# Weight casts on GpSimd, scratch stores on ScalarE's queue: a recurrent layer on 8 cores

## The chip, the cores and the metric

One Trainium2 chip; the kernel runs on all 8 of its cores, each with one batch element of the input. The metric is the device time in microseconds of the slowest core, for one execution. All cores run the same program on their own 4096 x 1024 slice.

## The reference

Each core gets x of shape [4096, 1024] (S = 4096, D = 1024, 16 heads of 64). In short:

```
xn = layernorm(x)
mq = xn @ Wq + bq;  mk = xn @ Wk + bk
q_w = softmax over S of (mq @ Wqa + bqa) / 8          # 16 heads
pooled_q = sum over S of q_w * mq, head by head
mqk = mk * pooled_q
k_w = softmax over S of (mqk @ Wka + bka) / 8
pooled_k = sum over S of k_w * mqk
s = (pooled_k * mq) @ Wt + bt + mq
h = square(relu(xn @ W_fc^T));  y = h @ W_proj^T       # 1024 -> 4096 -> 1024
cnt = number of spikes in 5 steps of a leaky threshold unit driven by y
out = x + s * silu(cnt / 5)
```

## The kernel before

The program is written as a plan: each call of `pl.comp` or `pl.dma` appends one instruction to one engine's list, with the waits that follow from what it reads and writes. Each engine executes its list in order. A DMA is issued by SyncE or GpSimd, so a DMA whose wait isn't over holds everything behind it on that engine.

**Start.** Two tiles of x are normalised and transposed (block 0). Then all weights of the main loop are loaded as f32 pieces of 128x512 (256 KB) to staging slots in OB, YS and XF, and cast to bf16 into AM (Wq), WA and WB (Wqa, Wka, pieces of 128x16), AB1 (WfcT) and AB2 (WprojT). `cast_piece` (line 254) does one piece: the load goes to the queue of its slot (four slots of eight on each of GpSimd and SyncE at first, then three of six), and the cast of the piece four before it is put into the plan ahead of it. Casts alternate between VectorE (line 273) and ScalarE (line 272). Both mark the staging half with a key of their own, so that casts of the same half follow each other. The order of the pieces is Wq, Wqa, Wka, then for each quarter q of the 4096 hidden columns the 16 pieces of WfcT and the 16 of WprojT.

**Main loop.** 16 blocks of 256 rows, each with 32 steps j. `p0_hmm(b, j)` multiplies 128 hidden columns (line 486, 8 matmuls), ScalarE applies Relu (line 491), VectorE squares (line 495); `p0_ymm` of three steps before adds to y (line 507, 4 matmuls). Between the steps, small closures ("thunks") are taken from two lists: `pa_q` prepares the next block (layernorm lines 327 to 344, transposes 365 and 369, stores of xn and of the token-major xn 378 and 384, mq = xn @ Wq in lines 397 to 405, the q scores 413 to 420 and their stores 424 and 427), one per step and a second one on even steps below 14; `pending` counts the spikes of the last block (lines 531 and 541) and stores the counts (545), one per odd step. After a block, ScalarE copies y out of PSUM (line 516). In the plan, block 0's mq comes after the startup casts, and so does the loop.

**Tail.** WkT is loaded and cast into AB2 (16 pieces, three slots, all on GpSimd), the stored xn is loaded again to AB1 and AB2 (lines 613 and 618), and a barrier follows. `pool_phase("q")` does the softmax over the 4096 columns and the pooling (lines 630 to 696). Then Wt is cast (16 pieces), WB is multiplied with pooled q (736) and with WkT (743), the k scores are computed from xn (784, 787), Wk is cast (16 pieces), `pool_phase("k")` follows, the mq tiles are loaded (796, 837), Wt is cast again and multiplied with pooled k (845). After a second barrier the last loop makes 32 output tiles (875 to 909), whose stores stay on GpSimd.

Of the kernel before, what the change touches and what calls it, by code (L numbers as in the profile page):

```python
# [23 lines left out]
NB, T0 = 16, 256  # L24
NT3 = 32
# [96 lines left out]
def build_nc(dbg=False):  # L122
    nc = bass.Bass("TRN2", target_bir_lowering=False)
# [30 lines left out]
    with ExitStack() as ctx:  # L154
# [22 lines left out]
        QSS = e(nc.sbuf_tensor("QSS", [16, 256], BF16))  # L177
        PS = [e(nc.psum_tensor(f"PS{i}", [128, 512], F32)) for i in range(8)]
        sems = {n: e(nc.semaphore(n)) for n in SEM_NAMES}
        GP_SEMS = ("pool", "lw0", "lw1", "lw4", "lw6", "sx0", "sx1",  # L180
                   "ln0", "ln2", "ln4", "ln6",
                   "tm0", "tm1", "mq0", "mq1", "sq", "sc0", "sc1", "so0", "so1",
                   "lmq0", "lmq1")
        SY_SEMS = ("lc", "lw2", "lw3", "lw5", "lw7", "l30", "l31", "l32",
                   "lb0", "lb1", "ltm0", "ltm1", "lqs",
                   "ln1", "ln3", "ln5", "ln7",
                   "cr0", "cr1")
        for eng_obj, own in ((nc.tensor, ("pe",)), (nc.scalar, ("act",)),
                             (nc.vector, ("dve",)), (nc.gpsimd, GP_SEMS),
                             (nc.sync, SY_SEMS)):  # L190
            for s_ in own:
                eng_obj.sem_clear(sems[s_])
# [3 lines left out]
        pl = Plan()  # L196
# [34 lines left out]
        ppc = [0]  # L231
# [22 lines left out]
        def cast_piece(dsrc_ap, dst_ap, dst_keys):  # L254
            mode = cast_nslots[0]
            if mode == 8:
                sl = ppc[0] % 8
                queue, sem, stg_full, skey = CAST_SLOTS[sl]
                wkeys = [(skey[0] + "p", sl)]
            else:  # L260
                rot = (0, 1, 2, 3, 4, 5) if mode == 4 else (0, 2, 4)
                sl = rot[ppc[0] % len(rot)]
                queue, sem, stg_full, skey, okeys = CAST_SLOTS_N[sl]
                wkeys = [("stgn", sl)] + okeys
            stg = stg_full[:, 0:dsrc_ap.shape[1]]
            while len(cast_pend) >= min(4, 8 if mode == 8 else
                                        (6 if mode == 4 else 3)):
                cast_pend.pop(0)()
            pl.dma(queue, sem, lambda g, a=dsrc_ap, s=stg: g.dma_start(s, a),
                   reads=[], writes=wkeys)  # L270
            ceng = ("vector", "scalar")[ppc[0] % 2]
            meth = (lambda e_, s_, d_: e_.copy(d_, s_)) if ceng == "scalar" else \  # L272
                   (lambda e_, s_, d_: e_.tensor_copy(d_, s_))  # L273
            cast_pend.append(lambda s=stg, d=dst_ap, k=list(dst_keys),
                             rk=wkeys[0], en=ceng, m=meth, sk=skey: pl.comp(
                en, lambda eng, s=s, d=d, m=m: m(eng, s, d),
                reads=[rk], writes=k + [sk]))
            ppc[0] += 1

# [18 lines left out]
        def a2keys(col, sz):  # L298
            return [("A2", i) for i in range(col // 512, (col + sz + 511) // 512)]
# [49 lines left out]
        def pa_tr_thunks(b):  # L349
            th = []  # L350
            xnb = SCA[:, (b % 2) * 2048:(b % 2) * 2048 + 2048]
            xtb = SCA[:, 4096 + (b % 2) * 2048: 4096 + (b % 2) * 2048 + 2048]
            kxnb = ("xnb", b % 2)
            kxtb = ("xtb", b % 2)

            def mkpair(cp):
                def go():
                    bank = PS[6 + cp % 2]
                    kps = ("ps", 6 + cp % 2)
                    for ci in range(2):  # L360
                        c = 2 * cp + ci
                        for t in range(2):
                            lt = xtb[:, t * 1024 + c * 128: t * 1024 + (c + 1) * 128]
                            ot = bank[:, ci * 256 + t * 128: ci * 256 + (t + 1) * 128]
                            pl.comp("tensor", lambda te, ot=ot, lt=lt: te.matmul(  # L365
                                ot, lt, I128[:], start=True, stop=True),
                                reads=[kxtb, ("I128",)], writes=[kps])
                    dst = xnb[:, 2 * cp * 256: 2 * cp * 256 + 512]
                    pl.comp("vector", lambda v, dst=dst, cp=cp: v.tensor_copy(  # L369
                        dst, PS[6 + cp % 2][:]), reads=[("ps", 6 + cp % 2)],  # L370
                        writes=[kxnb])
                return go
            for cp in range(4):
                th.append(mkpair(cp))

            def stores():
                pl.dma("gpsimd", f"sx{b % 2}",
                       lambda g: g.dma_start(xn_d[b], xnb),
                       reads=[kxnb], writes=[("xnd", b)])
                for t in range(2):  # L380
                    src_ = xtb[:, t * 1024:(t + 1) * 1024]
                    gt = 2 * b + t
                    pl.dma("gpsimd", f"tm{gt % 2}",
                           lambda g, src_=src_, gt=gt: g.dma_start(xtm_d[gt], src_),
                           reads=[kxtb], writes=[("xtmd", gt)])
            th.append(stores)
            return th

# [19 lines left out]
        def pa_qs(b):  # L408
            xts = SCA[:, 4096 + (b % 2) * 2048: 4096 + (b % 2) * 2048 + 2048]
            for eo in range(CH):  # L410
                lt = WA[:, eo * 16:(eo + 1) * 16]
                rh = xts[:, eo * 256:(eo + 1) * 256]
                pl.comp("tensor", lambda te, lt=lt, rh=rh, eo=eo: te.matmul(
                    PS[6][0:16, 0:256], lt, rh, start=(eo == 0), stop=False),
                    reads=[("WA", eo), ("mqs", b % 2, eo), ("xtb", b % 2)],
                    writes=[("ps", 6)])
            pl.comp("tensor", lambda te: te.matmul(
                PS[6][0:16, 0:256], BQA, BIAS3[0:1, 1088:1344], start=False, stop=True),
                reads=[("bqa",), ("ones3",)], writes=[("ps", 6)])
            pl.comp("scalar", lambda sc: sc.activation(  # L420
                QSS[:], PS[6][0:16, 0:256], AF.Copy, scale=SCALE),
                reads=[("ps", 6)], writes=[("qss",)])
            pl.dma("gpsimd", "sq",
                   lambda g, b=b: g.dma_start(qs_d[:, b * 256:(b + 1) * 256], QSS[:]),
                   reads=[("qss",)], writes=[("qsd", b)])
            pl.dma("gpsimd", f"mq{b % 2}",
                   lambda g, b=b: g.dma_start(mq_d[b], xts),
                   reads=[("mqs", b % 2, eo_) for eo_ in range(CH)] + [("xtb", b % 2)],
                   writes=[("mqd", b)])
# [36 lines left out]
        for eo in range(CH):  # L466
            pa_mq_group(0, eo)
        pa_qs(0)

        H2_COLS = (8192, 8448, 11776, 12032)  # L470
# [49 lines left out]
        def p0_spike_thunks(b):  # L520
            th = []
            for t in range(2):
                yt = YS[:, t * 1024:(t + 1) * 1024]
                kyt = ("ys", t)
                tile = 2 * b + t
# [7 lines left out]
                for i in range(4):  # L533
# [7 lines left out]
                        v.scalar_tensor_tensor(o, yt, tau, inn, ALU.is_gt, ALU.add),  # L541
                        reads=[kyt, ki], writes=[ko]))
                th.append(lambda cslot=cslot, tile=tile, kc=kc: pl.dma(
                    "gpsimd", f"sc{tile % 2}",
                    lambda g, cslot=cslot, tile=tile: g.dma_start(cnt_d[tile], cslot),  # L545
                    reads=[kc], writes=[("cntd", tile)]))
            return th
# [39 lines left out]
                pending = p0_spike_thunks(pb)  # L587
        for th in pending:
            th()
        pl.patch_total([("xnd", b) for b in range(0, NB, 2)], "gpsimd", "sx0")  # L590
        pl.patch_total([("xnd", b) for b in range(1, NB, 2)], "gpsimd", "sx1")
        pl.patch_total([("xtmd", g) for g in range(0, NT3, 2)], "gpsimd", "tm0")
        pl.patch_total([("xtmd", g) for g in range(1, NT3, 2)], "gpsimd", "tm1")
        pl.patch_total([("mqd", b) for b in range(0, NB, 2)], "gpsimd", "mq0")
        pl.patch_total([("mqd", b) for b in range(1, NB, 2)], "gpsimd", "mq1")
        pl.patch_total([("cntd", t) for t in range(0, NT3, 2)], "gpsimd", "sc0")
        pl.patch_total([("cntd", t) for t in range(1, NT3, 2)], "gpsimd", "sc1")

        SC1 = SCA[0:16, 0:4096]
        SC2 = SCA[0:16, 4096:8192]  # L600
# [228 lines left out]
        for bb in range(8, NB):  # L829
            if bb < 12:  # L830
                base = 8192 + bb * 2048
                dst, wkeys = AB2[:, base: base + 2048], a2keys(base, 2048)
            else:
                dst = SCA[:, (bb - 12) * 2048:(bb - 11) * 2048]
                wkeys = MQ_SLOT_KEYS[bb]
# [78 lines left out]

        pl.wait_all("sync", list(SY_SEMS))
        pl.wait_all("gpsimd", list(GP_SEMS))

        def replay(eng_name):
            def body(eng):
                for waits, fn, sem, n in pl.ops[eng_name]:  # L920
                    for s_, v_ in waits:
                        eng.wait_ge(sems[s_], v_)
                    if fn is not None:
                        inst = fn(eng)
                        inst.then_inc(sems[sem], n)
            return body
# [38 lines left out]
```

How the kernel before makes its waits and increments, by code:

```python
            def body(eng):  # L919
                for waits, fn, sem, n in pl.ops[eng_name]:
                    for s_, v_ in waits:
                        eng.wait_ge(sems[s_], v_)
                    if fn is not None:
                        inst = fn(eng)
                        inst.then_inc(sems[sem], n)
```

## Time and profile before

| | |
|---|---|
| median of 3 runs | 1737.05 us (1735.03 to 1737.5) |
| the profiled execution | 1740.37 us |
| its span on the slowest core (core 5) | 1738.7 us |
| spans of the 8 cores | 1719.2 to 1738.7 us |
| TensorE, VectorE, ScalarE, GpSimd busy | 76%, 43%, 22%, 9% |
| mean granted TensorE clock, core 5 | 0.927 |
| DMA traffic | 174.19 MB, 100 GB/s over the span |

Times in all rows are microseconds from the first instruction of core 5 in the profiled execution. The time of an execution is a little more than the span of its slowest core. A row of the timeline begins with start and duration; in brackets stands how long the engine was idle ahead of the instruction and who released it.

### The profile page before, as it was taken

What the parts mean: (1) busy time and instruction counts of PE and PEld (TensorE: products, weight loads), DVE (VectorE), ACT (ScalarE), POOL (GpSimd) and SP (SyncE); (2) the same over time, 40 slices, a digit from 0 to 9 for tenths busy, and PEclk for the clock granted to TensorE, in tenths of its full rate; (3) what the DMA queues carried; (4) which work ended last, traced back from release to release, by engine and by line L of the source; (5) the groups of instructions that cost most, each with busy time, mean ns of one, the idle gap of its engine ahead of it and who ended that gap; (6) DMA issues with size and microseconds to landing.
All of it is one profiled execution on the core that took longest, in us unless ns stands there. A gap on an engine that the chain in (4) does not pass through costs nothing.

```text
span 1738.7 us, 26867 instructions; the slowest of 8 cores (1719.2 to 1738.7 us)
## 1 busy us (share of the span) xinstructions
PE 1326.2 (76%) x8997; PEld 832.5 (48%) x8997; DVE 752.0 (43%) x1337; ACT 387.7 (22%) x836; POOL 155.5 (9%) x284
## 2 busy tenths in 40 slices
PE   0000699999999999999999999999940543539984
PEld 0000466666666666666666666666620221214442
DVE  3222436455365464464554654644440322224443
ACT  1222213213223123132232231231211011011211
POOL 1322000000000000000000000000001011011100
PEclk9999999999999999999999999999975655769998
DMA  5777211011011110110111111101058146147885
GB/s 153 235 244 250 90 49 56 31 50 58 29 62 43 44 56 31 61 56 25 56 45 42 56 48 45 55 20 49 8 177 279 37 164 193 44 154 236 256 243 174
DMA packets 62464, 174.19 MB, mean 100 GB/s; under 512 B 9671, under 2 KB 10071, under 8 KB 62314
## 3 DMA queue, kind: packets, MB, share of 16 engines
q1 hardware_dynamic: 35962, 84.19, 16.1%
q0 software_dynamic: 26368, 88.29, 14.5%
q8 instruction: 74, 1.21, 0.3%
q14 instruction: 60, 0.49, 0.1%
HBM read 121.99 MB, written 50.46 MB: 99 GB/s over the span
## 4 chain that ended last, share of the span: by engine, by line
PE 67%; DMA 17%; DVE 7%; issue 3%; ACT 3%; SPq 1%; POOL 0%; DVEq 0%; ACTq 0%; POOLq 0%
PE PS L507 26%; PE PS L486 25%; PE PS L397 6%; DMA AM<-cnt_scratch 4%; DMA OB<-WfcT 3%; DMA OB<-WprojT 3%; DMA OB<-WkT 2%; PE PS L875 2%; PE PS L654 2%; PE PS L401 2%; PE PS L784 1%; DVE OB L901 1%; ACT YS L516 1%; DMA XF<-Wt 1%; PE PS L365 1%
## 5 line engine op out<-in xcount | busy, mean ns | idle before, releaser
L507 PE MATMUL PS<-AB,AM 128*128 128x512 bf16 x2048 | 532.7, 380 | 6.1 <-ACT YS L516 4.4
L486 PE MATMUL PS<-SCA,AB 128*128 128x256 bf16 x4096 | 530.3, 273 | 0.0
L486 PEld LDWEIGHTS PS<-SCA,AB 128*128 128x128 bf16 x4096 | 400.5, 98 | 153.2
L495 DVE TENSOR_TENSOR AM<-RB 128x256 bf16<-128x256 f32 x512 | 217.1, 424 | 485.0 <-PE PS L507 270.4
L491 ACT ACTIVATE RB<-PS 128x256 f32<-128x256 f32 x512 | 196.7, 384 | 779.7 <-PE PS L486 327.5
L507 PEld LDWEIGHTS PS<-AB,AM 128*128 128x128 bf16 x2048 | 186.6, 98 | 160.2 <-issue 19.0
L397 PE MATMUL PS<-SCA,AM 128*128 128x256 bf16 x1024 | 136.9, 276 | 156.2 <-DVE SCA L405 134.4
L397 PEld LDWEIGHTS PS<-SCA,AM 128*128 128x128 bf16 x1024 | 100.6, 99 | 171.7 <-issue 159.0
L541 DVE SCALAR_TENSOR_TENSOR AM<-YS,AM 128x1024 bf16<-128x1024 f32 x128 | 156.0, 1219 | 0.9
L875 PE MATMUL PS<-AM,AB 128*128 128x512 bf16 x384 | 92.9, 392 | 41.2 <-issue 31.4
L545 POOL DMA_DIRECT2D cnt_scratch<-AM x32 | 20.5, 640 | 743.6 <-DVE AM L495 342.9
L645 PE MATMUL PS<-I,SCA 16*128 16x16 bf16 x64 | 2.0, 169 | 110.6 <-DVE SCA L640 110.6
L901 DVE TENSOR_TENSOR OB<-PS,YS 128x512 f32<-128x512 f32 x64 | 44.3, 692 | 91.2 <-ACT YS L894 33.4
L875 PEld LDWEIGHTS PS<-AM,AB 128*128 128x128 bf16 x384 | 36.8, 100 | 95.8 <-issue 59.8
L273 DVE CAST AB<-OB 128x512 bf16<-128x512 f32 x60 | 25.8, 432 | 118.0 <-DMA OB<-WfcT 41.8
L405 DVE CAST SCA<-PS 128x256 bf16<-128x256 f32 x128 | 54.1, 422 | 44.2 <-PE PS L397 29.1
L894 ACT ACTIVATE YS<-AM 128x1024 f32<-128x1024 bf16 x32 | 33.7, 1056 | 139.5 <-DMA AM<-cnt_scratch 135.3
L645 PEld LDWEIGHTS PS<-I,SCA 16*128 16x128 bf16 x64 | 1.9, 99 | 111.5 <-issue 111.5
L272 ACT CAST AB<-OB 128x512 bf16<-128x512 f32 x43 | 26.6, 617 | 128.3 <-DMA OB<-Wk 57.2
L365 PE MATMUL PS<-I,SCA 128*128 128x128 bf16 x256 | 25.2, 224 | 27.2 <-DVE SCA L344 26.4
L369 DVE CAST SCA<-PS 128x512 bf16<-128x512 f32 x64 | 43.8, 685 | 1.9 <-PE PS L365 1.3
L333 DVE TENSOR_REDUCE LNS<-SQ 128x1 f32<-128x1024 bf16 x32 | 38.9, 1216 | 8.5 <-ACT SQ L331 8.4
(126 smaller groups left out, 802.7 us busy)
## 6 DMA issues: line engine op xcount, KB each, us to landing
XF<-x SPq DMA_DIRECT2D x64, 512.0 KB, 4.5
out<-OB POOLq DMA_DIRECT2D x32, 512.0 KB, 6.7
xn_scratch<-SCA POOLq DMA_DIRECT2D x16, 512.0 KB, 3.1
xtm_scratch<-SCA POOLq DMA_DIRECT2D x32, 256.0 KB, 3.4
mq_scratch<-SCA POOLq DMA_DIRECT2D x16, 512.0 KB, 2.9
cnt_scratch<-AM POOLq DMA_DIRECT2D x32, 256.0 KB, 2.3
AB<-xtm_scratch SPq DMA_DIRECT2D x32, 256.0 KB, 9.6
AM<-cnt_scratch SPq DMA_DIRECT2D x32, 256.0 KB, 5.9
```

The source lines that it names most:

```text
L333: th.append(lambda: pl.comp("vector", lambda v: v.reduce_sum(ssq, SQ[:], axis=AX.X), reads=[("sq",)], writes=[kl]))
L365: pl.comp("tensor", lambda te, ot=ot, lt=lt: te.matmul(ot, lt, I128[:], start=True, stop=True), reads=[kxtb, ("I128",)], writes=[kps])
L369: pl.comp("vector", lambda v, dst=dst, cp=cp: v.tensor_copy(dst, PS[6 + cp % 2][:]), reads=[("ps", 6 + cp % 2)], writes=[kxnb])
L397: pl.comp("tensor", lambda te, bank=bank, lt=lt, rh=rh, d=d: te.matmul(bank[:, 0:256], lt, rh, start=(d == 0), stop=False), reads=wsmkeys( ...
L405: pl.comp("vector", lambda v, mqs=mqs, bank=bank: v.tensor_copy(mqs, bank[:, 0:256]), reads=[kb], writes=[("mqs", b % 2, eo), ("xtb", b % 2)])
L486: pl.comp("tensor", lambda te, hb=hb, lt=lt, rh=rh, c=c: te.matmul(hb[:, 0:256], lt, rh, start=(c == 0), stop=(c == 7)), reads=a1keys(c * ...
L491: pl.comp("scalar", lambda sc, rr=rr, hb=hb: sc.activation(rr, hb[:, 0:256], AF.Relu), reads=[khb], writes=[krr])
L495: pl.comp("vector", lambda v, h2=h2, rr=rr: v.tensor_mul(h2, rr, rr), reads=[krr], writes=[("h2", g3)])
L507: pl.comp("tensor", lambda te, yb=yb, lt=lt, rh=rh, j=j: te.matmul(yb[:], lt, rh, start=(j == 0), stop=(j == 31)), reads=[kh2] + a2keys(j ...
L541: v.scalar_tensor_tensor(o, yt, tau, inn, ALU.is_gt, ALU.add),
L875: pl.comp("tensor", lambda te, bank=bank, lt=lt, rh=rh, c=c: te.matmul(bank[:], lt, rh, start=(c == 0), stop=False), reads=[kmqb, ("WSM", ...
L901: v.tensor_mul(ot[:, nh * 512:(nh + 1) * 512], bank[:], gbuf[:, nh * 512:(nh + 1) * 512]),
```

## The change

Two things. First, all casts of weight pieces (startup, WkT, Wt, Wk, Wt again) go to GpSimd; VectorE and ScalarE have none of them. Half of the loads of these pieces were and are issued by GpSimd. Second, the stores of xn, token-major xn, mq, q scores and spike counts to scratch memory in HBM go from GpSimd's list to ScalarE's, with their semaphores. The output stores stay on GpSimd.

```diff
@@ cast_piece
-            ceng = ("vector", "scalar")[ppc[0] % 2]
-            meth = (lambda e_, s_, d_: e_.copy(d_, s_)) if ceng == "scalar" else \
-                   (lambda e_, s_, d_: e_.tensor_copy(d_, s_))
             cast_pend.append(lambda s=stg, d=dst_ap, k=list(dst_keys),
-                             rk=wkeys[0], en=ceng, m=meth, sk=skey: pl.comp(
-                en, lambda eng, s=s, d=d, m=m: m(eng, s, d),
+                             rk=wkeys[0], sk=skey: pl.comp(
+                "gpsimd", lambda eng, s=s, d=d: eng.tensor_copy(d, s),
                 reads=[rk], writes=k + [sk]))
@@ pa_tr_thunks, stores
-                pl.dma("gpsimd", f"sx{b % 2}",
+                pl.dma("scalar", f"sx{b % 2}",
                        lambda g: g.dma_start(xn_d[b], xnb),
...
-                    pl.dma("gpsimd", f"tm{gt % 2}",
+                    pl.dma("scalar", f"tm{gt % 2}",
@@ pa_qs
-            pl.dma("gpsimd", "sq",
+            pl.dma("scalar", "sq",
...
-            pl.dma("gpsimd", f"mq{b % 2}",
+            pl.dma("scalar", f"mq{b % 2}",
@@ p0_spike_thunks
-                    "gpsimd", f"sc{tile % 2}",
+                    "scalar", f"sc{tile % 2}",
@@ after the loop, eight lines of this kind
-        pl.patch_total([("xnd", b) for b in range(0, NB, 2)], "gpsimd", "sx0")
+        pl.patch_total([("xnd", b) for b in range(0, NB, 2)], "scalar", "sx0")
@@ at the end
         pl.wait_all("gpsimd", list(GP_SEMS))
+        pl.wait_all("scalar", [s_ for s_ in SC_SEMS if s_ != "act"])
```

## Rows read from the trace of the kernel before

**Rows 1.** Windows: window, its length, busy time per engine, clock, DMA share, GB/s.

```profile
111.00:184.00 73.00, 0.00 (x0) 0.00 (x0) 15.30 (x35) 21.59 (x35) 18.34 (x33) 1.00 0.79 253
196.00:1282.00 1086.00, 1074.14 (x7606) 716.99 (x7604) 549.30 (x1023) 274.89 (x681) 60.84 (x107) 1.00 0.13 45
```

**Rows 2.** Waits of 26 to 190 us, and the timeline at the last cast.

```profile
PE PS L397 <- DVE SCA L405: 134.4, 1, 134.4
...
185.27 0.06 DVE AB L273
...
185.61 0.43 DVE SCA L405
```

**Rows 3.** Groups by line: shapes xcount, busy us, mean ns, idle before.

```profile
L273 DVE CAST AB<-OB 128x512 bf16<-128x512 f32 x60 | 25.8, 432 | 118.0 <-DMA OB<-WfcT 41.8
...
L272 ACT CAST AB<-OB 128x512 bf16<-128x512 f32 x43 | 26.6, 617 | 128.3 <-DMA OB<-Wk 57.2 <-DVE AB L273 45.1 <-DMA OB<-WkT 23.3
...
L541 DVE SCALAR_TENSOR_TENSOR AM<-YS,AM 128x1024 bf16<-128x1024 f32 x120 | 146.2, 1219 | 0.1
```

**Rows 4.** Line 269, 26 to 190 us: duration ns min/median/max, first and last start.

```profile
L269 SPq DMA_DIRECT2D OB<-WfcT x20: 327/328/393, 53.3 to 163.0; - x20
L269 POOL DMA_DIRECT2D OB<-WfcT x20: 546/546/713, 53.5 to 162.8; - x20
...
DMA to landing us min/median/max: 1.7/5.4/8.6
```

**Rows 5.** Landing of line 269 at 1430 to 1475 us, and of line 307 (x).

```profile
DMA to landing us min/median/max: 2.4/4.2/9.0
...
DMA to landing us min/median/max: 3.5/3.9/6.1
```

**Rows 6.** Timeline at the first casts of WfcT.

```profile
60.31 0.96 DVE L273 CAST AB<-OB 128x512 bf16<-128x512 f32 x2 [5.18 <-DMA OB<-WfcT]
```

**Rows 7.** Timeline of the start, SyncE's and GpSimd's queues and the first cast.

```profile
21.92 0.43 SPq L269 DMA_DIRECT2D YS<-Wq  x1
...
26.06 0.67 POOL L378 DMA_DIRECT2D xn_scratch<-SCA  x1 [25.37 <-DVE SCA L369]
...
35.33 0.43 DVE L273 CAST AM<-OB 128x512 bf16<-128x512 f32 x1 [9.88 <-DMA OB<-Wq]
```

**Rows 8.** The end of block 0 (timeline), and one group of line 486 (chain).

```profile
266.84 2.41 ACT L516 COPY YS<-PS 128x512 f32<-128x512 f32 x4
...
1271.49 0.87 PE PS L486 x8
```

**Rows 9.** Timeline around an xn store in block 1.

```profile
293.63 0.68 DVE L369 CAST SCA<-PS 128x512 bf16<-128x512 f32 x1
...
294.70 0.38 ACT L491 ACTIVATE RB<-PS 128x256 f32<-128x256 f32 x1 [1.58 <-PE PS L486]
```

**Rows 10.** First load and last cast of WkT (timeline), one window between.

```profile
1294.90 0.55 POOL L269 DMA_DIRECT2D OB<-WkT  x1
...
1345.63 0.62 ACT L272 CAST AB<-OB 128x512 bf16<-128x512 f32 x1 [4.54 <-DMA OB<-WkT]
...
1330.00:1335.00 5.00, 0.00 (x0) 0.00 (x0) 0.43 (x1) 1.23 (x2) 1.09 (x2) 0.50 1.00 336
```

**Rows 11.** Timeline after the q pooling.

```profile
1394.30 0.17 DVE L699 COPY PQ<-PS 128x8 f32<-128x8 f32 x1 [0.65 <-PE PS L696]
...
1409.62 1.16 DVE L736 TENSOR_SCALAR WB<-WB,PQ 128x16 bf16<-128x16 bf16 x8
```

**Rows 12.** Timeline: last k scores, the reduction, and line 675.

```profile
1457.15 0.47 DVE L787 TENSOR_SCALAR SCA<-PS,RS 16x256 bf16<-16x256 f32 x1 [3.93 <-PE PS L784]
...
1470.72 4.40 DVE L630 TENSOR_REDUCE RS<-SCA 16x1 f32<-16x4096 bf16 x1
...
1507.09 5.24 PE L675 MATMUL PS<-AB,AM 128*16 128x512 bf16 x16 [0.72 <-DVE AM L669]
```

**Rows 13.** Timeline of the second load of Wt.

```profile
1526.13 0.55 POOL L269 DMA_DIRECT2D XF<-Wt  x1
...
1532.56 0.43 DVE L273 CAST AM<-XF 128x512 bf16<-128x512 f32 x1 [13.87 <-DMA XF<-Wt]
...
1545.05 3.25 DVE L845 TENSOR_SCALAR AM<-AM,PK 128x1024 bf16<-128x1024 bf16 x8
```

More of the change, by code:

```diff
@@ L179, in build_nc @@
         sems = {n: e(nc.semaphore(n)) for n in SEM_NAMES}
[L180 to L183, printed above, removed]
+        GP_SEMS = ("pool", "lw0", "lw1", "lw4", "lw6", "so0", "so1",
+                   "ln0", "ln2", "ln4", "ln6", "lmq0", "lmq1")
         SY_SEMS = ("lc", "lw2", "lw3", "lw5", "lw7", "l30", "l31", "l32",
@@ L187, in build_nc @@
                    "cr0", "cr1")
-        for eng_obj, own in ((nc.tensor, ("pe",)), (nc.scalar, ("act",)),
+        SC_SEMS = ("act", "sx0", "sx1", "tm0", "tm1", "mq0", "mq1", "sq",
+                   "sc0", "sc1")
+        for eng_obj, own in ((nc.tensor, ("pe",)), (nc.scalar, SC_SEMS),
                              (nc.vector, ("dve",)), (nc.gpsimd, GP_SEMS),
@@ L589, in build_nc @@
             th()
-        pl.patch_total([("xnd", b) for b in range(0, NB, 2)], "gpsimd", "sx0")
[L591 to L597, printed above, removed]
+        pl.patch_total([("xnd", b) for b in range(0, NB, 2)], "scalar", "sx0")
+        pl.patch_total([("xnd", b) for b in range(1, NB, 2)], "scalar", "sx1")
+        pl.patch_total([("xtmd", g) for g in range(0, NT3, 2)], "scalar", "tm0")
+        pl.patch_total([("xtmd", g) for g in range(1, NT3, 2)], "scalar", "tm1")
+        pl.patch_total([("mqd", b) for b in range(0, NB, 2)], "scalar", "mq0")
+        pl.patch_total([("mqd", b) for b in range(1, NB, 2)], "scalar", "mq1")
+        pl.patch_total([("cntd", t) for t in range(0, NT3, 2)], "scalar", "sc0")
+        pl.patch_total([("cntd", t) for t in range(1, NT3, 2)], "scalar", "sc1")
         SC1 = SCA[0:16, 0:4096]
```

## The prediction

> **What bounds the kernel now.** I read the stages first (busy time of each engine by window), then the chain that ended last, then the order of instructions where the chain leaves TensorE. The kernel has three parts: a start of about 186 us in which weights are loaded and cast, a main loop to about 1282 us in which TensorE is full, and a tail of short stages. In the start the DMA engines are 79% busy at 253 GB/s while TensorE does nothing [rows 1]. The reader should look at what TensorE waits for there: it is the VectorE copy of line 405, which stands in VectorE's queue behind all startup casts, 134.4 us of waiting, and it runs 0.4 us after the last cast [rows 2]. Nothing that the first main-loop steps compute with is missing for that long: block 0's step j needs only the j-th WprojT rows and the WfcT columns of its quarter, and the weights are loaded quarter by quarter. So not the weights bind the start but the order in which VectorE and ScalarE take casts and everything else.
>
> **The casts leave VectorE and ScalarE: the start.** 144 pieces of 128x512 and 16 of 128x16 are cast at startup. The large ones cost VectorE 432 ns and ScalarE 617 ns [rows 3]. No GpSimd cast is in this trace, so I bound it: from below 432 ns, from above 1219 ns, the dearest elementwise instruction of the loop (VectorE's 128x1024 with two inputs). GpSimd spends 546 ns on a DMA instruction for which SyncE spends 328 [rows 4], 1.66 times as much; the same factor on 432 and 617 gives 0.72 and 1.02. I take 0.9 us.
>
> How often a piece can then go through has two limits. GpSimd's own work for four pieces is four casts and two DMA issues, 4 x 0.9 + 2 x 0.55, and some 0.5 of semaphore gaps: 5.2 us. And since cast i-4 now stands ahead of load i in GpSimd's own queue, four pieces also cost one turn of issue, landing and cast. Landing took 5.4 us with six loads in flight at near-full rate [rows 4]; where the DMAs are less pressed 4.2 us, and 3.9 us for the twice as large x tiles in the loop [rows 5]. I take 4.2: 0.9 + 0.1 + 0.55 + 4.2 = 5.75 us for four, 1.44 us for one piece. Before it was (185.3 - 60.3) / 127 = 0.98 us, from the first WfcT cast to the last cast [rows 2, 6].
>
> The first GpSimd load left at 26.06 + 0.67 + 2 x 0.54 = 27.8 us, because three stores that wait for VectorE stood ahead of it, and landed for a cast at 35.33. With the stores on ScalarE it leaves at about 9 us; what then holds the second cast is SyncE's load at 21.92, landed near 26.5 [rows 7]. That is 8 us earlier, spent again on slower Wq pieces (12 x 0.5 = 6) and on the small ones (four turns of issue, landing and cast, 3.8 us each by my estimate, for the 9 us they take now: 6). WfcT starts at 64 instead of 60. The last cast is at 64 + 127 x 1.44 = 247 us, 62 us later than now.
>
> Against that, VectorE and ScalarE have no casts any more, so lines 405, 420, 491 and 495 run when TensorE feeds them, and block 0 is computed while its weights arrive. Its last product (line 507, j=31) is done at 266.84 now [rows 8]. Then it follows the last cast: from the last WfcT piece on TensorE has 11 groups of line 486 and 11 of line 507 at 0.87 us each [rows 8], 19 us, and some prep for block 1, in the 16 x 1.44 = 23 us of the last WprojT pieces; I allow 5 us for what is left and for a slow clock after the waits. 247 + 5 = 252, against 266.8: **-15 us**. VectorE's and GpSimd's accesses might get in each other's way during block 0: at most line 495's 32 instructions of 0.42, 13.6 us if each holds a cast for its whole length; I take half, **+7 us**.
>
> The Trainium skill (SBUF — State Buffer, the section on the shared port pair) says that a VectorE instruction with two SBUF inputs, or in a 2-port mode, and a GpSimd one exclude each other for their whole length. No row here shows a GpSimd cast beside one. By that rule the whole 13.6 would count, and line 369's and 344's copies with it. The same skill (GPSIMD Engine Reference, section 3.1) has a GpSimd loop of 512 elements at 769 ns at best; no run here shows it, and by it the piece rate would be set by landing, 1.41 us.
>
> **The stores go to ScalarE's queue: the loop.** Seven DMA issues for a block of 68 us, by SyncE's row 0.33 us each [rows 4]. Behind them stand the Relus of line 491, and behind these line 495 and TensorE. The store of xn waits for the fourth copy of line 369; it is thunk 25 of the prep, one step after that copy. In a sample block the copy ends at 294.31 and the Relu ahead of the store at 295.08 [rows 9], so the store waits for nothing and three issues fill 1.0 of the 1.35 us until the next Relu. The other four follow work that is already done. Cost 0; if they were not covered, 105 x 0.33 = 35 us at the very most.
>
> **The end of the loop.** The 16 WkT loads stand in GpSimd's queue behind the last count store, which waits for ten VectorE instructions; the first leaves at 1294.90, and the last cast ends at 1346.25 [rows 10]. The rest of that stage is 15 MB of xtm and xn reloads on SyncE, and the DMA engines are full, 336 GB/s at 1330 to 1335 [rows 10]. With an empty queue the WkT loads go out right after startup, and their casts write rows of AB2 whose last use is in j=0 to 7 of block 15. They end in the loop. Taken out are 4.19 MB, 13 us at 320 GB/s, and the 6 us from the end of the full rate at 1340 to 1346, which are the last WkT turn: **-19 us**.
>
> **The q stage.** Now line 736 (WB x PQ) stands behind 8 VectorE casts of Wt: PQ is there at 1394.47, line 736 starts at 1409.62 [rows 11]. It and line 743 will follow PQ at once: **-15 us**. The casts go on on GpSimd from 1389 to about 1412 beside line 784.
>
> **The k stage.** VectorE's reduction of line 630 now waits behind 8 Wk casts, from 1457.62 to 1470.72: **-13 us**. The Wk pieces are needed by line 675, 36.4 us after line 630 starts [rows 12]. In times of now less 15, line 630 starts at 1442.6 and line 675 at 1479; the Wk casts begin when SyncE's pieces land, about 1448, and 15 x 1.44 make 1470. Covered by 9 us.
>
> **The last Wt.** Its loads on GpSimd start behind the mq loads, at 1526.13; first cast 6.4 us later, last multiply ends at 1548.30 [rows 13], 22.2 us in all. After: 6.4 + 3 x 5.75 + 4 x 0.95 + 0.5 = 28: **+6 us**. Nothing covers this one. The last stage is not touched.
>
> **The sum.** -15 + 7 - 19 - 15 - 13 + 6 = -49 us. The profiled execution took 1740.4 us (1.7 around its span of 1738.7), so 1691; its time lies 3.3 above the median of the runs, 1737.05, and against that the forecast is 1688.
>
> **The rivals.** *The slow cast* (the other side). GpSimd's work per piece, c + 0.4, becomes the bound above c = 1.08 (4c + 1.6 = 4.85 + c). Each tenth of a microsecond in c then costs 12.7 us at the start and 1.6 in the last Wt. Without the +7, which a measured c would hold, I have 56 us to lose: at p = 1.44 + 56/143 = 1.83, so c about 1.43 us, nothing is left. At c = 2.0 the start costs 122 more than forecast and the last Wt 15: about 1818. For it: GpSimd is the slower one in the rows that can be compared. Against: it would have to be 3.3 times VectorE's time, twice the factor of the DMA instruction. By the port rule above (the Trainium skill) this side gets likelier; its cost in rows is the 13.6 us, which alone does not turn the sign.
>
> *The landing stays.* If a load takes 5.4 us also at the lower rate (other cores load at the same time), a piece costs 1.74 us, the last cast is at 285, and the sum is -49 + 38 + 4: about 1730. Against it: 4.2 and 3.9.
>
> *The casts hide.* If landing drops under 3.5 us and c to 0.6, GpSimd's work of 1.0 us a piece binds, as before the DMAs: the last cast near 192, TensorE then about 12 behind: -63 instead of -15, no loss in the last Wt: about 1630.
>
> *Block 0 does not start early*, because something else holds it (a store in ScalarE's queue, an x tile behind SyncE's cast loads). Then the 62 us are paid and nothing is got for them: -49 + 15 + 62 - 7 = +21, about 1758. Against it: I followed each operand of block 0 to its writer and found only weights.
>
> **How the numbers follow.** Forecast case (1650 to 1715) 0.55; landing stays 0.13; casts hide 0.11; slow cast 0.14; block 0 held 0.07. Bounds: c at 0.62 and landing 3.9 give about 1670; c at 1.22 gives 1.62 us a piece, +26, about 1714; the hidden casts and the kept landing reach 1630 and 1730. The range 1642 to 1732 leaves out some of the hidden case and the two slow ones. Runs of this kernel spread by 0.15%, so 0.2% (3.5 us) is what a measurement can tell: faster 0.79, within 0.02, slower 0.19.
>
> **What would show it.** GpSimd: 208 casts of 128x512 near 0.9 us, no wait of TensorE for line 405 beyond a few us, first line 486 product near 90 us, TensorE waiting for GpSimd casts in block 0, the last startup cast near 247 and block 0's evacuation (line 516) near 252; from there 15 blocks of 68.5 us as before, and ScalarE's DMA issues near 0.33 us. WkT casts before the loop's end; the barrier 46 instead of 65 us behind it; lines 736 and 630 right behind what they need; the last Wt stage longer by 6 us. The forecast is wrong if a cast is over 1.4 us, if loads keep 5.4 us, or if loop steps grow because a Relu stands behind a store.

## The result and the profile after

The changed kernel takes 1644.38 us (median) against 1735.53 for the kernel before in the same runs: ratio 0.947, 95% interval 0.9455 to 0.9485, 91 us faster. The forecast was 1688 with 1642 to 1732 as its range, so the time lies 2 us above the lower end. Disturbed executions, in which one die runs at a lower clock, are left out of all ratios and of the times below (without them the changed kernel's median is 1643.98).

The profiled execution took 1642.48 us, its span is 1640.9 (core 3; lines are three lower than in the kernel before, so 507 is now 504, 736 is 733). First GpSimd's casts and VectorE's squares of line 492 (495 before), groups by line:

```profile
L273 POOL CAST AB<-OB 128x512 bf16<-128x512 f32 x103 | 65.4, 638 | 1027.7 <-PE PS L483 964.0 <-DMA OB<-Wk 21.4 <-DMA OB<-WprojT 20.6
L273 POOL CAST AB<-YS 128x512 bf16<-128x512 f32 x16 | 10.0, 628 | 7.6 <-DMA YS<-WprojT 4.3 <-DMA YS<-WfcT 3.1
L492 DVE TENSOR_TENSOR AM<-RB 128x256 bf16<-128x256 f32 x512 | 228.9, 447 | 576.8 <-PE PS L504 261.1
```

A cast takes about 0.63 us, not 0.9. The timeline shows that casts overlap: two that don't wait for each other start 0.55 us apart (122.97 and 123.52 here, both with 0.62 of length).

```profile
122.44 0.54 POOL L269 DMA_DIRECT2D OB<-WprojT  x1
122.97 0.62 POOL L273 CAST AB<-XF 128x512 bf16<-128x512 f32 x1
123.52 0.62 POOL L273 CAST AB<-OB 128x512 bf16<-128x512 f32 x1
124.08 0.54 POOL L269 DMA_DIRECT2D XF<-WprojT  x1
124.61 1.28 POOL L273 CAST AB<-OB 128x512 bf16<-128x512 f32 x2
```

The start answers to [rows 1, 2]: the busy shares by window, and the waits of 0 to 280 us. TensorE now works while the weights arrive. It stops 32 times for GpSimd's casts, 78.6 us in all, and the mean clock that it was granted there is 0.70 to 0.80 of 2.4 GHz (a mix of the levels 1.2 and 2.4). Its 134.4 us of waiting for the VectorE copy are gone.

```profile
95.00:140.00 45.00, 18.03 (x108) 10.42 (x108) 9.90 (x15) 4.29 (x11) 31.33 (x56) 0.70 0.79 206
180.00:222.00 42.00, 27.28 (x164) 16.25 (x163) 7.03 (x15) 4.21 (x11) 28.16 (x49) 0.80 0.76 231
...
PE PS L483 <- POOL AB L273: 78.6, 32, 8.5
```

The places that carry the sum, from the timeline (answers to [rows 6 to 8] and [rows 10 to 13]):

```profile
59.66 0.61 POOL L273 CAST AB<-OB 128x512 bf16<-128x512 f32 x1 [3.39 <-DMA OB<-WfcT]
220.75 1.64 POOL L273 CAST AB<-OB 128x512 bf16<-128x512 f32 x2 [2.54 <-DMA OB<-WprojT]
224.62 2.41 ACT L513 COPY YS<-PS 128x512 f32<-128x512 f32 x4
1235.26 0.33 SPq L598 DMA_DIRECT2D SCA<-qs_scratch  x1
1286.58 4.41 DVE L627 TENSOR_REDUCE RS<-SCA 16x1 f32<-16x4096 bf16 x1 [35.19 <-DMA AB<-xn_scratch]
1330.66 0.17 DVE L696 COPY PQ<-PS 128x8 f32<-128x8 f32 x1 [0.65 <-PE PS L693]
1330.94 2.05 DVE L733 TENSOR_SCALAR WB<-WB,PQ 128x16 bf16<-128x16 bf16 x8
1380.87 4.41 DVE L627 TENSOR_REDUCE RS<-SCA 16x1 f32<-16x4096 bf16 x1
1456.64 0.48 DVE L842 TENSOR_SCALAR AM<-AM,PK 128x1024 bf16<-128x1024 bf16 x1 [1.32 <-POOL AM L273]
```

Two places of the kernel before that the rows ahead of the prediction don't show, the load of the q scores and the first reduction:

```profile
L601 SPq DMA_DIRECT2D SCA<-qs_scratch x1: 325/325/325, 1277.7 to 1277.7; - x1
...
L630 DVE TENSOR_REDUCE RS<-SCA x2: 4400/4404/4407, 1348.1 to 1470.7; 16x1 f32<-16x4096 bf16 x2
```

Set against the same places before, the length of each stage. The end of block 0 is where ScalarE's first copy of y out of PSUM starts, the end of the loop is the load of the q scores:

| stage | before | after | difference | forecast |
|---|---|---|---|---|
| to the end of block 0 | 266.8 | 224.6 | -42.2 | -8 |
| to the end of the loop | 1010.9 | 1010.6 | -0.3 | 0 |
| to the reduction of the q stage | 70.4 | 51.3 | -19.1 | -19 |
| to WB x PQ | 61.5 | 44.4 | -17.1 | -15 |
| to the reduction of the k stage | 61.1 | 49.9 | -11.2 | -13 |
| to the last multiply with PK | 77.6 | 76.3 | -1.3 | +6 |
| to the end of the span | 190.4 | 183.8 | -6.6 | 0 |
| sum | 1738.7 | 1640.9 | -97.8 | -49 |

The spans differ by 97.8, the medians by 91: core 5 was the slowest in the profile before and core 3 is now. The stages that carry the sum don't hang on that: block 0 ends 38 to 48 us earlier on every one of the eight cores, and 40.4 on core 3 (265.0 before). On core 3 the last stage was 187.8 us before. In the runs below the same stage, which none of them changes, took 181 to 192 us, so I read nothing into its 6.6.

### The profile page after: what moved, and what is told of

The parts are those of the page before. It is cut to its first block, busy times and chain, and to the rows that moved or that the text cites. A ratio compares the mean times of both kernels' runs of the same rounds, so it can differ in the third digit from the quotient of the medians.

```text
span 1640.9 us, 26681 instructions; the slowest of 8 cores (1630.7 to 1640.9 us)
## 1 busy us (share of the span) xinstructions
PE 1340.9 (82%) x8997; PEld 835.3 (51%) x8997; DVE 723.7 (44%) x1225; ACT 322.2 (20%) x724; POOL 217.5 (13%) x396
## 4 chain that ended last, share of the span: by engine, by line
PE 69%; DMA 16%; DVE 5%; issue 3%; ACT 2%; SPq 2%; POOL 2%; DVEq 0%; POOLq 0%; ACTq 0%
PE PS L504 26%; PE PS L483 25%; PE PS L394 6%; PE PS L872 3%; DMA AM<-cnt_scratch 3%; DMA OB<-WfcT 2%; PE PS L651 2%; DMA OB<-WprojT 2%; PE PS L781 2%; PE PS L398 1%; POOL AB L273 1%; SPq L610 1%; DVE OB L898 1%; ACT YS L513 1%; DMA AB<-xn_scratch 1%
## 5 line engine op out<-in xcount | busy, mean ns | idle before, releaser
L483 PE MATMUL PS<-SCA,AB 128*128 128x256 bf16 x4096 | 541.3, 274 | 78.6 <-POOL AB L273 78.6
L492 DVE TENSOR_TENSOR AM<-RB 128x256 bf16<-128x256 f32 x512 | 228.9, 447 | 576.8 <-PE PS L504 261.1
L273 POOL CAST AB<-OB 128x512 bf16<-128x512 f32 x103 | 65.4, 638 | 1027.7 <-PE PS L483 964.0
L903 DVE TENSOR_TENSOR OB<-OB,XF 128x1024 f32<-128x1024 f32 x32 | 39.2, 1226 | 3.3
L324 DVE TENSOR_REDUCE LNS<-XF 128x1 f32<-128x1024 f32 x32 | 38.8, 1213 | 0.1
```

The lines of the kernel that those rows point to most:

```text
L273: "gpsimd", lambda eng, s=s, d=d: eng.tensor_copy(d, s),
L483: pl.comp("tensor", lambda te, hb=hb, lt=lt, rh=rh, c=c: te.matmul(hb[:, 0:256], lt, rh, start=(c == 0), stop=(c == 7)), reads=a1keys(c * ...
L492: pl.comp("vector", lambda v, h2=h2, rr=rr: v.tensor_mul(h2, rr, rr), reads=[krr], writes=[("h2", g3)])
L903: pl.comp("vector", lambda v, ot=ot, xt=xt: v.tensor_add(ot, ot, xt), reads=[("xf3", t % 2), ("ob3", t % 2)], writes=[("ob3", t % 2)])
```

## The experiments

All are built from the changed kernel unless said otherwise; three rounds each. Times are medians, ratios are against the kernel before in the same rounds, with their 95% interval. A run's profile is that of its slowest core unless said otherwise.

**Half the change: only the casts, only the stores.** In the first, the diff's `"scalar"` queue is `"gpsimd"` again everywhere; in the second, the casts alternate between VectorE and ScalarE.

> The casts are on GpSimd, the stores stay in GpSimd's list as before the change. Theory (three places of gain from queue order): block 0 still overlaps the weight loads, the q and k stages still gain 15 and 11, but the first GpSimd load waits again for the stores of block 0 (about 8 us later start, most of it passed on to the end of block 0), and the WkT loads stand again behind the last count store, so the stage between loop and barrier is again about 65 us instead of 46. 1644 + 8 + 19 = about 1671 us. Rival (the casts alone do it, the stores' queue is of no account): 1644 to 1650.

> The stores are in ScalarE's list, the casts alternate between VectorE and ScalarE as before. Theory: TensorE still waits for line 402 until the last cast, block 0 doesn't overlap, lines 733 and 627 still stand behind casts. Gained are at most the 8 us of the early first load and, since three WkT loads leave before the loop ends but their casts stand behind VectorE's spike counts, some 5 to 9 us there: 1735 - 8 - 7 = about 1720 us. Rival (the stores' move carries the WkT gain by itself): about 1708.

Measured: casts only 0.9851 (0.9817 to 0.9885), 1710 us; stores only 0.9907 (0.9882 to 0.9933), 1718 us. The second hits. The first is 39 us above the theory: 66 us of the 91 hang on the stores, though the stores alone are worth some 17. Waits of the kernel with the casts only, 26 to 300 us, its copies of y out of PSUM, and GpSimd's timeline at the last startup casts:

```profile
DVE SCA L402 <- DMA xtm_scratch<-SCA: 57.7, 1, 57.7
PE PS L394 <- DVE SCA L402: 53.8, 1, 53.8
...
L513 ACT COPY YS<-PS x64: 581/586/593, 259.7 to 1275.0; 128x512 f32<-128x512 f32 x64
...
216.41 1.36 POOL L273 CAST AB<-OB 128x512 bf16<-128x512 f32 x2 [1.95 <-DMA OB<-WprojT]
...
219.31 1.08 POOL L381 DMA_DIRECT2D xtm_scratch<-SCA  x2
```

VectorE's copy of block 1's first mq group writes over the token-major xn of block 1, whose store comes in the plan behind the startup casts. On GpSimd it waits for all of them and is issued at 219.31, TensorE stands 54 us, and block 0 ends at 259.7 instead of 224.6 (35 us). I had looked for stores behind casts on ScalarE, not for the one on GpSimd if it stayed. The WkT stage is 18 us longer, as expected. These two make 53 of the 61 us between the spans of the two kernels; the other 8 are spread over later stages, and no run explains them. To part the two, only the count stores go back to GpSimd:

> The changed kernel, but the stores of the spike counts stay in GpSimd's list; those of xn, token-major xn, mq and q scores are on ScalarE. The run with the casts alone lost 35 us at the end of block 0 and 18 us between loop and barrier against the changed kernel. Theory: the 35 us come from the token-major store of block 1, which stands behind all startup casts on GpSimd and holds line 402; the 18 us from the last count store ahead of the WkT loads. This kernel removes the first only: end of block 0 near 224, WkT stage again about 69 us, total about 1662 us. Rival (count stores also hold block 0, or the 18 us have another cause): 1644 or 1690.

```diff
-                    "scalar", f"sc{tile % 2}",
+                    "gpsimd", f"sc{tile % 2}",
```

Measured 0.9599 (0.9575 to 0.9623), 1664 us: a hit. Block 0 ends early again, and GpSimd's timeline after the loop has the WkT loads behind the count stores:

```profile
L512 ACT COPY YS<-PS x64: 581/587/594, 221.2 to 1236.5; 128x512 f32<-128x512 f32 x64
...
1248.85 0.54 POOL L541 DMA_DIRECT2D cnt_scratch<-AM  x1 [5.67 <-DVE AM L537]
1249.38 0.54 POOL L268 DMA_DIRECT2D OB<-WkT  x1
```

Both parts are shown. The count stores ahead of WkT cost 16 to 18 us: the stage is 67 to 69 us long on the eight cores here, 51 to 52 in the changed kernel. The other four kinds of store on GpSimd cost 35. That it is the one of token-major xn which holds block 0 is what the wait names; it was not moved by itself.

**Start or tail only on GpSimd.** A flag chooses the casting engine up to, or from, the WkT casts; all stores are on ScalarE.

> As the changed kernel up to the end of the loop; the casts of WkT, Wt, Wk and Wt alternate between VectorE and ScalarE again. Theory: keeps the 42 us of the start; loses the q gain (17), the k gain (11) and most of the WkT gain (some 14 of 19), 1644 + 42 = about 1686 us. Rival (the start is worth more than the milestone at the end of block 0 says): under 1675.

> Startup casts alternate between VectorE and ScalarE as before, the casts of WkT, Wt, Wk and Wt are on GpSimd, all stores on ScalarE. Theory: the tail's gains are 19 + 17 + 11 = 47 us, and some of the 8 us of the early first load: 1735 - 47 - 5 = about 1683 us. With the run that has only the start on GpSimd it adds up to the whole: the two gains together are about 91 us. Rival (parts overlap, the sum is more than the whole): the two gains sum to well over 100.

Measured 0.9693 (0.967 to 0.9716), 1682 us, and 0.9698 (0.9679 to 0.9717), 1683 us: 53 us gained by each, against the whole 91. Both times hit. That the two gains add up to 91 missed, they make 106, as its rival had it. They overlap by 15 us, close to the 17 that the stores alone give, which are in both.

**Block 0 held until the last cast.**

> The changed kernel with one barrier of all engines behind the startup casts, so that block 0 may not start before the last cast. Theory (the start gains by overlap of block 0 with the weights, against a slower stream of pieces): last cast near 220 us as in the changed kernel or a little earlier, then the 81 us that block 0 and its start took in the kernel before: end of block 0 near 301, 77 us later than 224.6, total about 1720 us. Rival (VectorE and ScalarE being free is what helps, the overlap is small): under 1680.

```diff
         cast_startup_weights()
+        pl.barrier()
```

Measured 0.9894 (0.9841 to 0.9948), 1722 us: a hit. The first WkT load leaves at 216.15, so the stream of casts is even 6 us shorter, and block 0 ends at 302.5, 78 us later than 224.6 and 36 later than in the kernel before. So the start's gain is the overlap: that VectorE and ScalarE are free of casts brings none of it by itself.

```profile
L514 ACT COPY YS<-PS x64: 581/586/592, 302.5 to 1317.5; 128x512 f32<-128x512 f32 x64
```

**The price of a cast.**

> The changed kernel with every cast done twice (the same data to the same place), which prices a slow GpSimd cast. A cast then costs 1.12 us by the spacing of casts. Theory by my sum: four pieces cost GpSimd 8 x 0.56 + 2 x 0.54 = 5.6 us, and a turn of landing about 5.6 too; a piece 1.40 to 1.45 instead of 1.28, 127 x 0.15 = 19 at the start, 16 x 0.15 = 2 in the last Wt: about 1665 us, still far below the kernel before. Rival (GpSimd and the landing add up without cover): a piece 1.28 + 0.56 = 1.84, 71 + 9 us: about 1724.

Measured 0.9864 (0.9844 to 0.9883), 1714 us, 49 above the theory. GpSimd's timeline, three pieces and one load:

```profile
119.53 1.36 POOL L273 CAST AB<-OB 128x512 bf16<-128x512 f32 x2
120.83 0.54 POOL L269 DMA_DIRECT2D OB<-WfcT  x1
121.36 1.37 POOL L273 CAST AB<-YS 128x512 bf16<-128x512 f32 x2
122.67 1.36 POOL L273 CAST AB<-XF 128x512 bf16<-128x512 f32 x2
```

The two casts of a piece write the same place, so in the plan the second waits for the first. It starts 0.75 us behind it instead of 0.55, and a pair takes 1.31 us instead of 1.11. Four pieces are 4 x 1.31 + 2 x 0.53 = 6.3 us of GpSimd's work, 1.57 a piece, and (279.6 - 70.1) / 127 = 1.65 were measured; WfcT also starts 10 us later. Block 0 ends at 280.6. So 0.75 us more per cast costs 70 us of time: GpSimd's work is the bound there. In proportion, an estimate, the 91 us would be used up by a cast of 1.5 us, near the 1.43 of the prediction's rival.

**What limits a piece.**

> The changed kernel, but the cast of a piece is put into the plan six pieces after its load instead of four, so GpSimd's loads run six ahead. Theory (a piece costs a quarter of issue + landing + cast, 1.28 us, because GpSimd's loads can't be more than four ahead): a piece costs about 1.0 us again, limited by the DMA engines as in the kernel before; last cast about 190 us instead of 222, block 0 ends about 198, since TensorE then has little slack, and the last Wt load is some 3 us shorter: about 1620 us. Rival (GpSimd's own work or the DMA engines bind): 1640 to 1646.

> The changed kernel with the cast of a piece planned five pieces after its load. With six, a GpSimd load waits for the cast directly ahead of it (0.56 us each, 30 times in block 0), and a piece costs 1.14 us. Theory: with five there is one cast between, so GpSimd's own work is 0.83 us and the turn of landing (4.3 + 0.56 + 0.54) / 5 = 1.08 us; a piece about 1.08, last startup cast near 195, the whole about 1623 us, 5 below the run with six. Rival (the landing grows as more loads are in flight): the same as with six, 1628, or between it and 1644.

```diff
-            while len(cast_pend) >= min(4, 8 if mode == 8 else
+            while len(cast_pend) >= min(6, 8 if mode == 8 else
```

Six: 0.9371 (0.9339 to 0.9404), 1628 us. Five: 0.9397 (0.9383 to 0.9411), 1631 us. Both miss by 8 us. Loads further ahead do gain 13 to 16 us, so the turn of load and cast was the limit at four; but a piece costs 1.14 and 1.13 us, not 1.0. With six, GpSimd waits for its own last cast ahead of each load:

```profile
120.08 0.62 POOL L273 CAST AB<-OB 128x512 bf16<-128x512 f32 x1
121.26 0.57 POOL L269 DMA_DIRECT2D OB<-WfcT  x1 [0.56 <-POOL AB L273]
121.82 1.17 POOL L273 CAST AB<-OB 128x512 bf16<-128x512 f32 x2
123.55 0.54 POOL L269 DMA_DIRECT2D OB<-WfcT  x1 [0.56 <-POOL AB L273]
```

From load to load are 2.29 us for two pieces, 1.14 a piece, with GpSimd at work or in that wait all the time: there it is the limit. With five that wait is gone, but the landing grew. Line 269 over 120 to 180 us in the changed kernel, with its four ahead, and with five:

```profile
DMA to landing us min/median/max: 2.7/4.3/7.3
...
DMA to landing us min/median/max: 4.2/5.2/7.2
```

The rival held: five gains nothing over six. GpSimd's casts into AB wait 28 us for landings with five ahead, 57 with four. With six the landing did not grow (medians of 3.7 to 4.7 us by stretch). Why it grows with five and not with six was not tried.

**All loads on SyncE.** Every slot's queue is `"sync"`; the second run puts the load of the q scores behind the WkT casts in the plan; the third also drops the second load and cast of Wt.

> The changed kernel with all loads of weight pieces on SyncE, GpSimd only casts. Theory: GpSimd's work per piece falls from 0.83 to 0.56 us and each slot is loaded again as soon as its cast is done, six in flight as before the change; pieces about 1.0 us, block 0 ends near 200. But the WkT loads now stand behind x tile loads of the loop only, which costs nothing, and in the tail the loads of Wk stand behind the waiting xn loads of SyncE: about 1622 us. Rival (GpSimd's queue was not the limit): about 1644.

> All loads of weight pieces on SyncE, as in the earlier run, but the WkT loads and casts stand ahead of the load of the q scores in the plan. In the earlier run that load waited for the end of the loop, WkT behind it, and the stage was 73 us long instead of 51. Theory: the WkT loads go out in block 15 again and the stage is 51 us: 1625 - 21 = about 1604 us. Rival (with all loads on one queue the stage is long for another reason): 1620 to 1626.

> As the kernel with SyncE's loads and WkT first, and Wt loaded and cast once: the second load and cast of Wt is left out, since nothing overwrites the first one before it is multiplied with pooled k. The result is the reference's. Theory: after the k stage only the mq loads and the multiply are left; from the last mq load's issue to the last multiply now 22 us, then some 6 us of landing: 16 us less, about 1588 us. Rival (the barrier waits for something else there): over 1598.

```diff
-            ("gpsimd", "lw0", OB[:, 0:512], ("stg", 0)),
+            ("sync", "lw0", OB[:, 0:512], ("stg", 0)),
...
-        pl.dma("sync", "lqs", lambda s: s.dma_start(SC1, qs_d.ap()),
...
         cast_nslots[0] = 2
...
         cast_flush()
+        pl.dma("sync", "lqs", lambda s: s.dma_start(SC1, qs_d.ap()),
...
```

The first: 0.9352 (0.9325 to 0.938), 1626 us. The time is near the expected 1622, but by luck. Block 0 ends at 191.7 on core 3, 33 us before the changed kernel, where 24 were expected. And the WkT loads, said to cost nothing, stand behind the load of the q scores, which waits for the end of the loop: the stage is 72.6 us long instead of 51.3. Its busy shares of 60 to 178 us, its waits of 1195 to 1280 us and its reduction, on core 3:

```profile
60.00:178.00 118.00, 71.31 (x408) 41.67 (x408) 27.38 (x51) 13.66 (x35) 74.17 (x120) 0.75 0.93 276
...
POOL AB L273 <- DMA OB<-WkT: 1029.6, 10, 1023.6
...
L627 DVE TENSOR_REDUCE RS<-SCA x2: 4408/4408/4408, 1275.1 to 1370.1; 16x1 f32<-16x4096 bf16 x2
```

With all loads on SyncE the DMA engines are 93% busy over these 118 us (79% in the changed kernel), and a piece costs 1.00 to 1.06 us in the three kernels.

With WkT first: 0.9262 (0.9238 to 0.9286), 1609 us, 5 above the theory; the stage is 1259.5 - 1207.5 = 52 us. With Wt once: 0.9173 (0.9156 to 0.919), 1592 us, 4 above its theory. It is the fastest kernel here, 144 us below the kernel before. The reduction with WkT first, and the eight multiplies with Wt once, which now follow each other without a wait for casts:

```profile
L627 DVE TENSOR_REDUCE RS<-SCA x2: 4407/4407/4407, 1259.5 to 1353.4; 16x1 f32<-16x4096 bf16 x2
...
L838 DVE TENSOR_SCALAR AM<-AM,PK x8: 478/478/485, 1393.2 to 1396.0; 128x1024 bf16<-128x1024 bf16 x8
```

## Why the prediction was right, and where it was off

Direction, mechanism and places were right. The gain was nearly twice the forecast, and the time lies just inside the range. Of the 49 us between the two sums in the table 34 lie in the start, 20 of them in the price of a piece. The rest is 7 in the last Wt and 7 in the last stage, which the change doesn't touch. So the place is explained, but a part of the size is the spread between cores.

- **The start, forecast -15 + 7, measured -42.** The term that was most off is the cost of a piece: 1.44 us forecast, (222.4 - 59.7) / 127 = 1.28 measured, 20 us over 127 pieces. Its cause is the cast, taken as 0.9 us and measured at 0.63 of length and 0.55 of spacing; landing, taken as 4.2, was 4.3 for the large pieces (59 to 222 us) and 4.1 with the small ones. My scaling of the DMA instructions' factor 1.66 on the VectorE and ScalarE casts was the wrong guide: the cast on GpSimd is as long as ScalarE's 617 ns. The turn of four was the right structure: 0.56 + 0.54 + 4.1 = 5.2 us, 1.30 a piece, and the runs with five and six ahead were faster. WfcT's first cast was at 59.7 instead of 64 (4 us), block 0 ended 2 us behind the last cast instead of 5 (3 us), and the 7 us for the shared port don't stand apart in the sum: 20 + 4 + 3 + 7 = 34. The prediction's own bound, a cast of 0.62 us and a landing of 3.9, gave 1670: with the right price of a cast its sum would still have been 26 us high.
- **The port.** VectorE's line 492 rose from 424 to 447 ns on the mean, with single ones at up to 1.56 us in block 0, and the eight line 733, beside Wt's casts, from 1.16 to 2.05 us. The timeline of the changed kernel has both orders, a square that starts beside a cast and a cast that starts beside a square:

```profile
81.36 0.62 POOL L273 CAST AB<-YS 128x512 bf16<-128x512 f32 x1
...
81.75 1.06 DVE L492 TENSOR_TENSOR AM<-RB 128x256 bf16<-128x256 f32 x1
81.91 0.62 POOL L273 CAST AB<-OB 128x512 bf16<-128x512 f32 x1
...
83.50 0.43 DVE L492 TENSOR_TENSOR AM<-RB 128x256 bf16<-128x256 f32 x1 [0.68 <-ACT RB L488]
...
83.63 0.77 POOL L273 CAST AB<-YS 128x512 bf16<-128x512 f32 x1 [1.10 <-DMA YS<-WprojT]
```

In both cases the one that starts later is the longer one. In the first 230 us the 24 squares that overlap a cast take 0.70 us on the mean, the other 13 take 0.42; the 128 casts of WfcT and WprojT are together 1.6 us longer than at 0.613 us each. That agrees with the exclusion which the Trainium skill (SBUF — State Buffer, the section Who interferes with whom) states for two SBUF inputs. The prediction counted the copies of line 369 (366 now) with them, and there it was wrong: they read PSUM, and the four that overlap a cast took 0.68 us, no longer than the other four. In time the port cost 1 us on the path in the q stage; in the start the squares are 6.5 us longer in all and the casts 1.6, together 8 where the prediction set 13.6 as the most; what the casts lose is inside the measured price of a piece. No run parts this from the waits for casts.
- **Stores, forecast 0 in the loop.** Right: 1010.6 us against 1010.9. That the stores left on GpSimd would have held block 0 (35 us) was not in the prediction, which priced only what the stores do on ScalarE.
- **WkT, forecast -19.** Right, -19.1, and put down to the count stores by the run that moved only these back (16 to 18 us of it).
- **q stage, forecast -15.** -17.1: line 733 follows PQ by 0.11 us. The other 2 us are the pooling's matmuls ahead of it, 44.1 instead of 46.2 us from reduction to PQ. The 16 matmuls of line 672 (675 before) alone took 3.61 us instead of 5.26, at a granted clock of 1.00 instead of 0.68; why the clock differs was not tried.
- **k stage, forecast -13.** -11.2: the reduction follows the last score by 0.1 us, but VectorE waits longer ahead of the last two steps of the k scores (2.97 and 4.14 us; before only the last one was long, 3.93).
- **The last Wt, forecast +6.** -1.3. The term fell with the cast: first load on GpSimd to last multiply is 21.8 us against 22.2, as the chain 6 + 3 x 5.2 would have it. On core 3 it was 21.7 before, so no change clear of the spread.
- **Rivals.** The slow cast was priced by the doubled cast (1.5 us instead of 1.43 for no gain) and was far off. Landing did not stay at 5.4 with four ahead. Block 0 was held only in the kernel with the stores on GpSimd and, as meant, by the barrier. "The casts hide" came nearest (1630, 14 us off, where the forecast was 44 off), but its piece of 1.0 us was reached only with all loads on SyncE: (188.6 - 53.6) / 127 = 1.06 with WkT first.

## What to carry to other kernels

With engines that take their lists in order, look for what stands behind a bulk job, not for how long the job takes: here the work of two engines moved to one that is no faster than either, the stream of weights ended 36 us later, and the kernel was 91 us faster, above all because a whole block's compute no longer stood behind it. Moving a job means looking at everything else on the queue that it moves to: without the stores' move 66 of the 91 us would have gone. And where one engine issues loads and casts in one list, as here, a load can be no further ahead than the casts are behind.

## What the runs showed of the hardware

- A GpSimd cast of 128x512 from f32 to bf16 takes 0.62 us in its row, and independent ones start 0.55 apart. Where a cast waits for the one directly ahead of it, it is 0.75 (the doubled casts). A DMA issue on GpSimd that waits for the cast directly ahead of it starts 0.56 us after that cast's end (with six ahead); one that doesn't wait starts 0.55 after its start.
- Beside a GpSimd cast, VectorE's f32 multiply with both inputs in SBUF went from 0.42 to 0.70 us on the mean and to 1.56 at most; its copies out of PSUM (0.42 and 0.68 us) did not change.
- A DMA issue is 0.32 to 0.39 us on ScalarE, as on SyncE, and 0.54 on GpSimd; 105 of them in the loop on ScalarE cost nothing (1010.6 us against 1010.9).
- With five loads ahead instead of four the median landing went from 4.3 to 5.2 us over 120 to 180, and a piece from 1.28 to 1.13 us.
